# The offset between four interleaved pieces grows from one step to three along the last wave of a vision tower

### What does this kernel compute?

```python
h = vit(x)                                        # patches, 4 layers (4 heads, MLP of 128), final norm
h = h + attn8(layernorm(h))                       # 8 heads of 8, softmax(q k * scale + table) v, projection
h = h + routed_ffn(layernorm(h))                  # 2 layers, one of 16 experts for each image pair, fixed route
h = h + attn16(layernorm(h))                      # 16 query heads, 1 key head, rotary, causal
h = h + top2_moe(layernorm(h))                    # 8 experts of 128, the best 2 for each token
```

### What was edited?

A new generator replaces `wave` for the last wave, on all four engines. A piece p does step n at tick n + p for the first four steps ("win"), at n + 2p for steps 4 to 11 (the first window pass and the new queries) and at n + 3p from step 12 on (the second window pass and all that follows). So piece 3 does step 0 at tick 3 instead of 9, step 4 at tick 10 instead of 13, and step 12 at tick 21 as before. It has no step at ticks 7 to 9 and 18 to 20; piece 2 has none at 6, 7, 16 and 17; piece 1 none at 5 and 14. The instructions of a step and the number of ticks stay.

```diff
+def widening(steps, first, second, skew):
+
+    def behind(n):
+        return 1 if n < first else 2 if n < second else skew
+
+    for t in range(steps + skew * (PIECES - 1)):
+        for p in range(PIECES):
+            for n in range(max(0, t - skew * p), min(steps, t + 1)):
+                if n + behind(n) * p == t:
+                    yield n, p
@@ TensorE, and the same line on ScalarE, VectorE and GpSimd
-            for step, p in wave(len(REST), REST_SKEW):
+            for step, p in widening(len(REST), 4, 12, REST_SKEW):
```

### Where does the old version spend its time?

How to read it: one execution, slowest core, us unless ns; L and a number is a source line. 1 busy time by engine, 2 the same in 40 slices (tenths; PEclk the granted TensorE clock), 3 DMA queues, 4 the chain that set the end, 5 groups by cost and what they waited for, 6 DMA issues and landing times.

```text
span 675.5 us, 21373 instructions
## 1 busy us (share of the span) xinstructions
PE 598.6 (89%) x9270; PEld 428.4 (63%) x9270; DVE 333.8 (49%) x711; ACT 397.4 (59%) x892; POOL 174.1 (26%) x238
## 2 busy tenths in 40 slices
PE   4999879988988988997688999995988989898997
PEld 3666547746756865773466877664766767675553
DVE  5567525325415513532347754678755477454200
ACT  3679646576567658657447866743354444352764
POOL 6000331202212112122531110136643265420000
PEclk9999969999999999999778999998887988788999
DMA  8999160000000000000000000000000000000000
GB/s 337 428 429 404 58 238 31 2 1 29 0 0 29 0 0 1 2 2 1 0 2 3 3 4 29 6 2 2 3 3 3 3 3 3 3 3 1 1 18 16
DMA packets 7184, 35.56 MB, mean 53 GB/s; under 512 B 3138, under 2 KB 3522, under 8 KB 4802
## 3 DMA queue, kind: packets, MB, share of 16 engines
q1 hardware_dynamic: 7106, 34.42, 12.8%
HBM read 33.86 MB, written 0.56 MB: 51 GB/s over the span
## 4 chain that ended last, share of the span: by engine, by line
PE 68%; DVE 13%; ACT 10%; issue 5%; POOL 2%; DMA 1%; DVEq 0%; SPq 0%; ACTq 0%; POOLq 0%
PE banks L421 7%; PE banks L747 7%; PE banks L407 4%; PE banks L501 4%; PE banks L267 4%; PE banks L333 4%; PE banks L300 4%; PE banks L553 3%; PE banks L271 3%; PE banks L1021 3%; PE banks L528 2%; PE banks L939 2%; PE banks L1008 2%; PE banks L387 2%; PE banks L508 2%
## 5 line engine op out<-in xcount | busy, mean ns | idle before, releaser
L381 POOL TENSOR_TENSOR ES<-ES,stats 98x272 f32<-98x272 f32 x48 | 31.8, 663 | 152.8 <-DVE stats L377 152.8
L1500 POOL TENSOR_TENSOR arena<-arena,NR 128x544 f32<-128x544 f32 x32 | 40.2, 1258 | 52.0 <-DVE NR L1320 52.0
L1100 ACT ACTIVATE arena<-arena 128x3072 f32<-128x3072 f32 x16 | 43.9, 2761 | 16.3 <-DMA arena<-in_img 11.2
L407 PEld LDWEIGHTS banks<-PH,VT 32*64 32x64 f32 x1536 | 40.4, 131 | 14.9 <-issue 12.6
L501 PE MATMUL banks<-Z,arena 64*128 64x272 f32 x256 | 46.5, 477 | 2.8 <-DVE NR L1320 2.0
L747 PE MATMUL banks<-arena,VT 128*64 128x256 f32 x384 | 46.8, 396 | 2.3 <-DVE VT L1249 2.3
L287 DVE TENSOR_TENSOR NR<-banks,NR 128x272 f32<-128x272 f32 x36 | 15.9, 442 | 65.7 <-ACT NR L283 65.4
L407 PE MATMUL banks<-PH,VT 32*64 32x68 f32 x1536 | 47.1, 224 | 0.0
L415 ACT COPY arena<-banks 128x272 f32<-128x272 f32 x96 | 32.7, 387 | 24.3 <-PE banks L407 24.1
L267 PE MATMUL banks<-X,consts 128*128 128x272 f32 x104 | 35.5, 444 | 9.5 <-POOL X L1452 6.2
L276 ACT ACTIVATE SQ<-banks 128x272 f32<-128x272 f32 x56 | 22.1, 395 | 33.8 <-PE banks L267 30.4
(11 more groups left out here) (192 smaller groups left out, 1296.8 us busy)
## 6 DMA issues: line engine op xcount, KB each, us to landing
arena<-in_img SPq DMA_DIRECT2D x16, 1536.0 KB, 11.4
arena<-in_ff_r SPq DMA_DIRECT2D x1, 2064.0 KB, 11.9
LW<-in_layers SPq DMA_DIRECT2D x4, 483.5 KB, 3.4
arena<-in_rot_w SPq DMA_DIRECT2D x1, 1216.0 KB, 7.2
PH<-in_w_patch SPq DMA_DIRECT2D x1, 768.0 KB, 3.8
arena<-in_win_w SPq DMA_DIRECT2D x1, 704.0 KB, 3.7
out<-arena SPq DMA_DIRECT2D x8, 68.0 KB
arena<-in_top_w SPq DMA_DIRECT2D x1, 512.0 KB, 3.4
```

Of the source, the lines that this page charges most:

```text
L381: nc.gpsimd.tensor_tensor(probs(p, half), probs(p, half), per_row(rc, p, half), ALU.mult).then_inc(probs_ready[p], 1)
L407: last = nc.tensor.matmul(bank(p, j % 2)[rows(half), HQ * s:HQ * s + HQ], VT[PAD * j:PAD * j + PAD, p, s, rows(half)], PH[PAD * j:PAD * j ...
L1100: nc.scalar.activation(sqi[tick % SQ_RING], img[tick % RING], ACT.Square).then_inc(img_sq, 1)
L1500: nc.gpsimd.tensor_tensor(q, q, NR[:, p].rearrange("p k (i t) -> p k i t", t=T), ALU.add).then_inc(r_done[p], 1)
```

### What were the times without the change?

| What | Value |
|---|---|
| Median of three runs | 678.3 us |
| The profiled execution: its time, its span | 677.37 us, 675.5 us |
| Mean granted clock of TensorE | 0.935 |
| PE busy | 598.6 us (89%) |
| PEld busy | 428.4 us (63%) |
| ACT busy | 397.4 us (59%) |
| DVE busy | 333.8 us (49%) |
| POOL busy | 174.1 us (26%) |

### What happened to the run time?

About level: a run takes 0.45% less time than it did.

The changed kernel takes 675.3 us, the median of 20 executions (671.50 to 680.67), against 678.16 us for the kernel before (20 executions, 675.60 to 683.09). The ratio is 0.9955, 95% interval 0.9938 to 0.9973: 0.45% faster, 3 us, inside the predicted range and about 2 us short of the predicted gain. Three executions in a slow state, two of the kernel before and one of the first experiment, are left out of all means and ratios.

What follows compares the result with a forecast made beforehand. The prediction took the chain inside one piece, not TensorE's load, to bound the last wave's start. From 678.3 us it took 5.8 us of waits, added 1.8 of new idle time and took 1.0 for clock: 673.3 us, range 669.0 to 678.5.

Steps and rivals of the forecast that it cites:

- What bounds the start: Last wave, 317 to 361 us: the chain inside one piece, not TensorE's own load, leaves TensorE 13 us idle.
- The norm waits: Third step's waits for the normalized input: about 2.3 of 3.8 us, on pieces 1 and 2, fall under other pieces' norms.
- The value-product waits: Fourth step's waits for window queries on ScalarE: about 5.5 of 8.5 us remain, 3.0 us saved.
- Small waits of piece 0: Small waits of piece 0 in the last wave, not specified further, shrink by about 0.5 us.
- Given back in thin ticks: Steps 14 to 20 of the wave, only two or three pieces under way: 1.8 us of new idle time.
- the sum: Whole kernel: 678.3 us less 5.8 saved, plus 1.8 given back, less 1.0 for the clock, giving 673.3 us.
- The clock: Start of the last wave: the denser order holds the granted clock a little higher, worth 1 us.
- The total of 5.0 us: Whole kernel: the gain forecast from 678.3 to 673.3 us, waits saved and clock less new idle time.
- The chances: Whole kernel: faster by over 0.5% 0.60, within 0.5% 0.31, slower 0.09.
- The way to the other side: Back-to-back query blocks delay piece 0, thinned steps leave TensorE idle at low clock; ends near 682 us; slower 0.09.

Runs made afterwards that it cites:

- the first experiment: Changed kernel with pieces one step apart in the first four steps, three apart from step 4 on; ratio 0.9978 against the kernel before (0.9946 to 1.001).

### Why was the prediction right, and which of its steps were not?

**The main cause.** The kernel became 0.45% faster (675.3 against 678.16 us, ratio 0.9955, interval 0.9938 to 0.9973) because the start of the last wave, where one piece alone could not keep TensorE busy, was filled with the norms, keys and values of the other pieces. This shows in two ways. In the one trace of each kernel TensorE's idle time from the wave's first centring to step 21 (from where the order is the old one again) fell from 14.1 to 11.3 us. And TensorE ran at a higher granted clock, 0.90 instead of 0.86 in that stage of the traces, 0.9373 instead of 0.9331 in the mean over 20 and 56 executions.

How the gain divides between the two is an estimate. Thirteen matmuls that nobody reads, put into TensorE's waits in the old order, raised the mean clock by 0.0093 and shortened the span by 3.0 us (plus or minus 1.5), about 0.33 us for each 0.001. By that rate the 0.0042 that the change gained in clock are worth about 1.4 of its 2.8 us (plus or minus 1.1). The 56 executions of the kernel before, fitted among themselves, differ by 0.40 us for each 0.001, which makes it 1.7 us. The remaining 1.1 to 1.4 us are then idle time that useful work covered. Both rates take the clock's worth to be the same wherever it rises, and that is not shown: in the one trace with the thirteen fillers the first 24 us of the wave went at 1.00 instead of 0.78, piece 2's keys came 1.5 us sooner, and by step 21 only 0.5 us of that was left, though the mean clock up to there was 0.91 instead of 0.86. With fillers put into the changed kernel as well, the time was 0.9917 of that before (interval 0.9890 to 0.9944), near the product of 0.9960 and 0.9955, and the span 5.1 us shorter at a clock 0.0111 higher. By 0.33 us for each 0.001 that clock accounts for 3.7 us and leaves 1.4 us over again; by 0.40 it accounts for 4.4 us and leaves 0.7. So the change is probably not the filler effect by another name, but the uncertainties do not exclude a larger or smaller share.

**What bounds the start: right.** The prediction said that the chain inside a piece, not TensorE's load, bounded the first 44 us. TensorE's waits shrank as pieces were brought together (idle time 14.1 to 11.3 us on the same matmuls), and six useless matmuls in piece 0's first waits even made the kernel faster (ratio 0.9973, interval 0.9952 to 0.9995).

**The norm waits, predicted 2.3 us saved on pieces 1 and 2: right.** These are the waits of the keys' matmul for the normalized input. Those of pieces 1 and 2, 0.9 and 1.4 us, were gone. That of piece 0 fell too, from 1.5 to 1.1 us, so all of them together fell from 3.8 to 1.1 us, by 2.7.

**The value-product waits, predicted 3.0 us saved: too much by 0.8 us.** They fell from 8.5 to 6.3 us. The steps one apart form a ring, ScalarE's block of key and query copies (3.0 us), then the value product, then the next piece's keys and queries, and it turned evenly in 5.14 us with a wait in each turn. Taking the key copies out of the block shortened the turn to 4.6 us and the waits to 3.2 us. With all pieces two apart, so that window-pass steps lay in those waits, they came to 3.8 us.

**Small waits of piece 0, predicted 0.5 us saved: right in size only.** The prediction did not say which. The first two, 0.9 us each, at the first centring and at the first variance, were the same after the change: they stand before any other piece has work that is ready. The 0.5 us came at piece 0's wait for its normalized input, where piece 1's centring now stands ahead; they are part of the 2.7 us above.

**Given back in thin ticks, predicted 1.8 us: right in size.** Waits of 1.4 us (projections of steps 14 and 16 of the wave) and 0.8 us (step 21's input) appeared where 0.9 us had been, and 0.3 us on probabilities earlier: 1.6 us. The reason given had a miscount: steps 14 to 20 were said to have two or three pieces under way, but they have three, and step 15 all four. From step 2 of the wave on only step 7 has two, and there the 0.3 us on probabilities came. With these the listed waits fell by 3.3 us net, and the idle time, with the short gaps that the list leaves out, by 2.8 us, against 4.0 in the sum.

**The clock, predicted 1 us: the weakest step, and mis-weighted.** In the one pair of traces the busy time up to step 21 fell by 1.1 us, which looks like a hit. But that stage gained 3.9 us there and the whole span only 2.1, as the part behind it, on an unchanged order, took 286.7 instead of 284.8 us. The sum treated the clock as a small extra on top of 4 us of idle time; over many executions it is, by the estimates above, half or more of the gain. The total of 5.0 us was too large by some 2 us: in the traces the idle time saved was 1.2 us less than summed, and 1.9 us of what the stage won were lost behind it, for which the sum had no term.

**The chances.** The forecast put 0.60 on more than 0.5% faster and 0.31 on within 0.5%; the measured 0.45% fell just short of the first, into the less likely of the two. That it lies inside the range of 669.0 to 678.5 us says little of the single terms, as the range was over three times as wide as the gain. The way to the other side, thin ticks that cost more than the start wins, did not come: 1.6 us of new waits against 4.9 us of old ones gone.

**What stays open.** Whether the tail's loss belongs to the change. The part behind step 21 has the same order in all eight traces. It took 283.2, 284.8 and 285.2 us where the pieces stood three apart from the start (with and without fillers), and 284.7, 286.7, 286.7, 287.4 and 288.2 us behind the denser starts. That hints at a small systematic loss, but one trace each does not show it. Nor is it known where in the kernel the fillers win their 3.0 us: their one trace shows 0.5 us up to step 21.

### What carries over to other kernels?

At the start of a software pipeline whose stages wait for one another, try offsetting the work items more closely than in the steady state; the exact offsets made no difference that could be seen here (two apart up to step 11 gave 0.9962, interval 0.9938 to 0.9986; one and then two apart gave 0.9955, interval 0.9938 to 0.9973). Count a gain at such a place as idle time plus clock, and test the clock by itself with matmuls that nobody reads before crediting the new order. When one wait is shortened, look for the next chain: moving 1.0 us of key copies per piece cut the value waits by 3.1 us and added 3.1 us of waits on the probabilities.

### What did the runs show of the hardware that I had not expected?

Useless work made the kernel faster: with thirteen matmuls of 240 columns in TensorE's waits the kernel took 0.9960 of the time before (interval 0.9931 to 0.9988), at a mean granted clock of 0.9424 instead of 0.9331. In its trace the clock stayed at 1.00 over the first 24 us of the wave, where it had been 0.78; piece 2's keys then came 1.5 us sooner, of which 0.5 us was left 73 us into the wave. None of the waits that the matmuls filled was longer than 2.6 us. The grant takes two values in the traces, 1.00 and 0.50 of full speed (2.4 and 1.2 GHz), and a stretch with both has a mean between them; before the change it fell to 0.50 at 321 us, with TensorE busy for 1.6 of the 4 us ahead of it:

```profile
317.00:319.00 2.00, 1.14 (x4) 0.44 (x4) 1.12 (x4) 1.35 (x4) 1.46 (x3) 1.00 0.00 0
319.00:321.00 2.00, 0.48 (x2) 0.30 (x2) 0.44 (x1) 0.92 (x2) 1.92 (x6) 0.99 0.00 0
321.00:323.00 2.00, 1.61 (x4) 0.67 (x2) 0.00 (x0) 1.23 (x3) 2.00 (x7) 0.50 0.00 0
```

The Trainium skill, page "TensorE: Matmul & The Clock Gate", section "What's actually happening", says the same of the two levels, and that the gate follows how busy the array has lately been; the rows above agree, with 1.00 falling to 0.50 behind 4 us in which TensorE was busy for 1.6 us.

When a low spell comes is partly chance. The changed kernel and one that differs from it only behind the first four steps of a piece (three apart there instead of two) have the same order on TensorE in the first six ticks of the wave; the first kept its full clock until 341 us, the second was at 0.50 from 319 us. A clock difference between two single traces is therefore no measure of a change; the mean over many executions is.
